# Intermediate x kept in SBUF over the used channels of a, its rows fetched by two DMA queues

**Profile.** One profiled execution on the slowest core, in us unless ns is written; L12 is line 12 of the kernel. 1 busy time (PEld: TensorE's weight loads), 2 busy tenths in 40 slices (PEclk: granted clock), 3 DMA queues, 4 the chain that ended last, 5 costly groups with the idle time before them and its releaser, 6 DMA issues. The chain is left out here.

```text
span 1102.0 us, 18675 instructions; the slowest of 8 cores (1088.2 to 1102.0 us)
## 1 busy us (share of the span) xinstructions
PE 945.8 (86%) x5114; PEld 714.6 (65%) x5114; DVE 744.3 (68%) x1995; ACT 758.4 (69%) x1651; POOL 724.8 (66%) x774
## 2 busy tenths in 40 slices
PE   3999999999999999999999957565665656999993
PEld 1899998888888888888888822222222225888882
DVE  6887788999999999999999511111111114799997
ACT  1688789999999999999999912112121221488886
POOL 2877756888898888888898822222222234688885
PEclk8999999999999999999999977889888886999997
DMA  9577778999999999899997879999999988637743
GB/s 278 142 198 194 214 198 223 266 297 261 305 302 289 264 302 286 287 293 299 279 284 261 253 237 323 309 312 317 312 311 317 309 269 266 240 128 233 230 167 121
DMA packets 85141, 285.92 MB, mean 259 GB/s; under 512 B 9264, under 2 KB 34352, under 8 KB 75952
## 3 DMA queue, kind: packets, MB, share of 16 engines
q1 hardware_dynamic: 85040, 284.73, 84.2%
HBM read 180.88 MB, written 103.81 MB: 258 GB/s over the span
## 5 line engine op out<-in xcount | busy, mean ns | idle before, releaser
L622 POOL TENSOR_TENSOR gated_b<-linear,gate 128x512 f32<-128x512 f32 x192 | 248.3, 1293 | 95.6 <-ACT linear L565 65.4
L853 PE MATMUL ps_x<-incoming,a_turned 128*48 128x384 f32 x768 | 166.9, 579 | 104.7 <-DMA incoming<-b_scratch 104.6
L452 DVE TENSOR_TENSOR zt_low<-ps_zt,zt_high 128x512 fp32r<-128x512 f32 x288 | 197.9, 687 | 50.9 <-ACT zt_high L553 50.3
L425 DVE BATCH_NORM_STATS2 stats<-incoming 128x6 f32<-128x256 f32 x576 | 224.9, 425 | 3.3 <-DMA incoming<-z_all 3.3
L605 POOL TENSOR_TENSOR zn<-incoming,rstd 128x384 f32<-128x384 f32 x252 | 205.1, 828 | 0.0
L829 POOL TENSOR_TENSOR square_sum<-square_sum,x_square 112x384 f32<-112x384 f32 x64 | 63.8, 997 | 205.0 <-ACT x_square L819 204.7
L853 PEld LDWEIGHTS ps_x<-incoming,a_turned 128*48 128x48 f32 x768 | 60.4, 139 | 211.0 <-issue 201.4
L804 DVE TENSOR_TENSOR raw_weights<-ps_x,raw_weights 112x384 f32<-112x384 f32 x64 | 35.7, 557 | 230.8 <-ACT x_square L819 230.8
L559 ACT ACTIVATE gate<-ps_gate,bgb_col 128x512 f32<-128x512 f32 x267 | 185.5, 695 | 7.4 <-PE ps_gate L676 2.9
L817 ACT ACTIVATE x_out<-ps_x 112x384 f32<-112x384 f32 x64 | 31.5, 492 | 218.4 <-DMA x_scratch<-x_out 199.3
L668 PE MATMUL ps_zt<-identity,zn 128*128 128x128 f32 x1152 | 173.2, 273 | 8.9 <-POOL zn L616 8.9
(11 more groups left out here) (163 smaller groups left out, 1808.3 us busy)
## 6 DMA issues: line engine op xcount, KB each, us to landing
incoming<-z_all SPq DMA_DIRECT2D x144, 512.0 KB, 9.3
b_scratch<-gated_b SPq DMA_DIRECT2D x71, 1024.0 KB, 7.5
incoming<-b_scratch SPq DMA_DIRECT2D x122, 576.0 KB, 13.5
gate_scratch<-own_gates SPq DMA_DIRECT2D x36, 256.0 KB, 3.5
x_scratch<-x_out SPq DMA_DIRECT2D x128, 72.0 KB, 10.9
fxt<-x_scratch SPq DMA_DIRECT2D x12, 768.0 KB, 8.2
fgate<-gate_scratch SPq DMA_DIRECT2D x12, 768.0 KB, 9.5
fz<-z_rows SPq DMA_DIRECT2D x12, 768.0 KB, 10.6
```

The lines of the kernel that those rows point to most:

```text
L425: dve.bn_stats(stats[s % STATS_RING][:, ((g % STATS_G) * GT + t) // 2, :], z_tiles(g)[:, t:t + 2].rearrange("p t c -> p c t")).then_inc(me ...
L452: dve.tensor_tensor(zt_low[g % zt_ring][:], ps_zt[g % turned_ring][:], zt_high[g % zt_ring][:].bitcast(F32), ALU.subtract).then_inc(low_do ...
L622: pool.tensor_tensor(to, linear[of_pool(g) % linear_slots][:], gate[g % gate_slots][:], ALU.mult)\
L853: last = pe.matmul(ps_x[m % x_ring][e * HALF_P:e * HALF_P + R, 0:L], at[:, n, d], b_raw[d % B_RING][:, n * L:(n + 1) * L], start=n == 0, s ...
```

**Starting point.**

| | us |
|---|---|
| median of the timed runs | 1101.88 |
| the profiled execution's own time | 1103.9 |
| its span on the slowest core | 1102.0 |
| spans of the eight cores | 1088.2 to 1102.0 |
| TensorE busy | 945.8 (86%) |
| ScalarE busy | 758.4 (69%) |
| VectorE busy | 744.3 (68%) |
| GpSimd busy | 724.8 (66%) |
| DMA, share of 16 engines | 84.2% |

**Reference program.**

```python
# layer 0
z_n = layernorm(z)
a = linear(z_n, Wa, ba) * sigmoid(linear(z_n, Wga, bga))
b = linear(z_n, Wb, bb) * sigmoid(linear(z_n, Wgb, bgb))
x = einsum('bijd,bjkd->bikd', a, b)          # for each channel d: a[d] @ b[d]
x = layernorm(x)                             # over the channels
z = z + linear(x, Wo, bo) * sigmoid(linear(z_n, Wgo, bgo))
# layer 1, with pair = z
left = pair @ W_left + b_left + pair @ W_eq + b_eq
right_sum = sum(pair @ W_right + b_right, axis=2)
out = (left * right_sum * sigmoid(pair @ W_gate + b_gate)) @ W_out + b_out
result = layernorm(out + pair)
```

**Patch.** x is no longer written to DRAM. ScalarE copies each pair's product straight to `x_all` in SBUF, 96 KB per partition. The last three quarters of that tensor hold a at first, now with the channel outermost; a pair's copy lands on channels of a that have been multiplied, or on the space ahead of a, which `project` uses for its work buffers. The last stage fetches x by DMA from SBUF to SBUF: for one row of the result, the 64 even channels lie on one partition and the 64 odd ones on the partition 64 further, and each fetch takes one partition's 64 x 384 elements apart onto 64 partitions. The fetches of even channels go through SP's queue and those of odd channels through ScalarE's, four rows at a time, in a ring of two. The order of the rows over the partitions is changed (`x_place`). Chunks of z, gate and result now have two rows instead of four, the ring for the sum before the last layernorm has six slots, and stores of the result come later in SP's order.

```diff
-CR = 4
+PAIRS = D // PAIR
+X_HEAD = PAIRS * L - D * LB * ROWS_OWN
+CR = 2
 CT = CR * LB
 CRING = 3
+SUM_RING = 6
+X_ROWS = 4
+X_RING = 2
+STORE_LAG = 6
+X_STEP = 4
+def x_place(n):
+    return n % (ROWS_OWN // X_STEP) * X_STEP + n // (ROWS_OWN // X_STEP)
...
+        x_all = sb("x_over_a", [P, PAIRS * L])
+        x_head = x_all[:, 0:X_HEAD]
+        at = x_all[:, X_HEAD:].rearrange("p (d n i) -> p d n i", d=D, n=LB)
-            at = shorter.enter_context(nc.sbuf_tensor("a_turned", [P, LB, D, ROWS_OWN], F32))
...
@@ project
-                    dve.tensor_tensor(at[:, u % LB, :, u // LB], own_bank(u)[:, 0:D], own_gates[h % OWN_SLOTS][:, u % GT, 0:D],
+                    dve.tensor_tensor(at[:, :, u % LB, x_place(u // LB)], own_bank(u)[:, 0:D], own_gates[h % OWN_SLOTS][:, u % GT, 0:D],
...
@@ triangle
-        x_out = [sb(f"x_out{k}", [PAIR_P, L]) for k in range(out_ring)]
+        x_out = [x_all[0:PAIR_P, m * L:(m + 1) * L] for m in range(PAIRS)]
...
-            def store(m):
-                sp.wait_ge(x_copied, m + 1)
-                for e in range(PAIR):
-                    sp.dma_start(x_view[PAIR * m + e], x_out[m % out_ring][e * HALF_P:e * HALF_P + R])\
-                        .then_inc(x_stored[m % out_ring], 16)
...
-            for d in range(B_EARLY, B_RING):
+            for d in range(B_EARLY, D):
                 load_b(d)
...
                 act.wait_ge(x_multiplied, PAIR * (m + 1))
-                wait(act, x_stored[m % out_ring], (m // out_ring) * 16 * PAIR)
-                act.activation(x_out[m % out_ring][:], ps_x[m % x_ring][0:PAIR_P, 0:L], ACT.Identity).then_inc(x_copied, 1)
+                act.activation(x_out[m], ps_x[m % x_ring][0:PAIR_P, 0:L], ACT.Identity)
...
@@ finish
-        xt = sbs("fxt", [D, CR * L], CRING)
-        s_sum = sbs("s_sum", [P, CT, D], CRING)
+        xt = sbs("fxt", [D, X_ROWS, L], X_RING)
+        s_sum = sbs("s_sum", [P, CT, D], SUM_RING)
...
+        def load_x(engine, e, c):
+
+            wait(engine, q_ready, (c - X_RING + 1) * X_ROWS)
+            x_rows = x_all.rearrange("p (m k) -> p m k", k=L)
+            for n in range(c * X_ROWS, (c + 1) * X_ROWS):
+                at = e * HALF_P + x_place(n)
+                engine.dma_start(xt[c % X_RING][e:D:PAIR, n % X_ROWS], x_rows[at:at + 1])\
+                    .then_inc(x_loaded[c % X_RING], 16)
...
-                wait(sp, q_ready, left)
-                sp.dma_start(xt[k][:], x_dram[:, c * CR * L:(c + 1) * CR * L]).then_inc(x_loaded[k], 16)
                 wait(sp, y_part_ready, left)
-                sp.dma_start(gate0[k][:], gate0_view[c]).then_inc(gate0_loaded[k], 16)
+                sp.dma_start(gate0[k][:], gate0_view[:, c * CT:(c + 1) * CT]).then_inc(gate0_loaded[k], 16)
...
+            load_x(sp, 0, 0)
             for c in range(CRING):
                 load(c)
-            for c in range(chunks + 2):
+                if c + 1 < X_RING:
+                    load_x(sp, 0, c + 1)
+            for c in range(chunks + STORE_LAG):
                 if c + CRING < chunks:
                     load(c + CRING)
-                if 0 <= c - 2 < chunks - 1:
-                    store(c - 2)
+                if (c + 1) % (X_ROWS // CR) == 0:
+                    n = (c + 1) // (X_ROWS // CR) - 1 + X_RING
+                    if n < ROWS_OWN // X_ROWS:
+                        load_x(sp, 0, n)
+                if 0 <= c - STORE_LAG < chunks - 1:
+                    store(c - STORE_LAG)
...
+            for c in range(X_RING):
+                load_x(act, 1, c)
             for r in range(steps):
+                c = r // X_ROWS - 1 + X_RING
+                if r >= X_ROWS and r % X_ROWS == 0 and c < ROWS_OWN // X_ROWS:
+                    load_x(act, 1, c)
                 step(r)
```

More of the change, by code:

```diff
@@ L112, in scratch @@
         return nc.dram_tensor(name, (D, size + PAD), F32, kind="Internal").ap()[:, 0:size]
-    b_dram, x_dram = scratch("b_scratch", TOKENS), scratch("x_scratch", TOKENS_OWN)
-    gate0_dram = nc.dram_tensor("gate0_scratch", z_rows.shape, F32, kind="Internal").ap()
+    b_dram = scratch("b_scratch", TOKENS)
+    gate0_dram = nc.dram_tensor("gate0_scratch", (P, TOKENS_OWN // P, D), F32, kind="Internal").ap()
     with ExitStack() as ctx:
@@ L126, in bass_pair_layers @@
         }
-        for n, outputs in (("own", OWN), ("own_b", OF_B), ("b", OF_B)):
-            const[n + "_high"] = sb(n + "_high", [D, len(outputs) * D], F32R)
-            const[n + "_low"] = sb(n + "_low", [D, len(outputs) * D], F32R)
         for n in ("Wo", "Wle"):
@@ L149, in bass_pair_layers @@
         x_sum = raw["weights"][0:PAIR_P, 0:L // D].rearrange("p a b -> p (a b)")
-        square_sum = sb("square_sum", [PAIR_P, L])
+        square_sum = raw["weights"][0:PAIR_P, L // D:2 * L // D].rearrange("p a b -> p (a b)")
+        x_all = sb("x_over_a", [P, PAIRS * L])
+        x_head = x_all[:, 0:X_HEAD]
+        at = x_all[:, X_HEAD:].rearrange("p (d n i) -> p d n i", d=D, n=LB)
         with ExitStack() as shorter:
-            at = shorter.enter_context(nc.sbuf_tensor("a_turned", [P, LB, D, ROWS_OWN], F32))
+            for n, outputs in (("own", OWN), ("own_b", OF_B), ("b", OF_B)):
+                for part in ("_high", "_low"):
+                    const[n + part] = shorter.enter_context(nc.sbuf_tensor(n + part, [D, len(outputs) * D], F32R))
             incoming = shorter.enter_context(nc.sbuf_tensor("incoming", [P, LOAD_RING * LOAD_G * GT * D], F32))
@@ L156, in bass_pair_layers @@
             project(nc, z_all, b_dram, gate0_dram, {"weights": weights, "columns": columns, "rows": rows},
-                    raw, const, at, incoming, b_loaded)
-            triangle(nc, at, incoming, b_loaded, b_dram, x_dram, x_sum, square_sum)
-        finish(nc, z_rows, gate0_dram, x_dram, x_sum, square_sum, out, const)
+                    raw, const, at, x_head, incoming, b_loaded)
+            triangle(nc, at, x_all, incoming, b_loaded, b_dram, x_sum, square_sum)
+        finish(nc, z_rows, gate0_dram, x_all, x_sum, square_sum, out, const)
 OWN, OF_B = ("Wa", "Wga", "Wgo"), ("Wb", "Wgb")
@@ L166, with project @@
 ROWS_SIZE = sum(copies for _, copies in ROWS) * D
-def project(nc, z_all, b_dram, gate0_dram, given, raw, const, at, incoming, b_loaded):
+def project(nc, z_all, b_dram, gate0_dram, given, raw, const, at, x_head, incoming, b_loaded):
     batch = BATCH_G * GROUP
@@ L200, in project @@
         rstd = [sb(f"rstd{k}", [P, tiles]) for k in range(STATS_RING)]
-        zn = [sb(f"zn{k}", [P, GT, D]) for k in range(zn_ring)]
+        places = (x_head[:, k * GROUP:(k + 1) * GROUP] for k in range(X_HEAD // GROUP))
+        zn = [next(places).rearrange("p (t d) -> p t d", d=D) for _ in range(zn_ring)]
         zt_high = [sb(f"zt_high{k}", [D, GROUP], F32R) for k in range(zt_ring)]
         zt_low = [sb(f"zt_low{k}", [D, GROUP], F32R) for k in range(zt_ring)]
-        gate = [sb(f"gate{k}", [D, GROUP]) for k in range(gate_slots)]
-        linear = [sb(f"linear{k}", [D, GROUP]) for k in range(linear_slots)]
+        gate = [next(places) for _ in range(gate_slots)]
+        linear = [next(places) for _ in range(linear_slots)]
         own_gates = [sb(f"own_gates{k}", [P, GT, 2 * D]) for k in range(OWN_SLOTS)]
@@ L359, in store_gate0 @@
                 tile = h * GT
-                sp.dma_start(gate0_dram[tile // CT][:, tile % CT:tile % CT + GT], own_gates[h % OWN_SLOTS][:, :, D:])\
+                sp.dma_start(gate0_dram[:, tile:tile + GT], own_gates[h % OWN_SLOTS][:, :, D:])\
                     .then_inc(gate0_stored[h % OWN_SLOTS], 16)
@@ L738, in b_slot, with triangle @@
     return incoming[:, k * LB * L:(k + 1) * LB * L]
-def triangle(nc, at, incoming, b_loaded, b_dram, x_dram, x_sum, square_sum):
+def triangle(nc, at, x_all, incoming, b_loaded, b_dram, x_sum, square_sum):
     b_view = b_channels(b_dram)
-    x_view = x_dram.rearrange("d (i k) -> d i k", k=L)
-    x_ring, out_ring, pairs = 6, 3, D // PAIR
+    x_ring = 6
     R = ROWS_OWN
@@ L758, in triangle @@
         banks_cleared = sem("banks_cleared")
-        x_stored = [sem(f"x_stored{k}") for k in range(out_ring)]
         x_multiplied = sem("x_multiplied")
-        x_copied = sem("x_copied")
         x_squared = sem("x_squared")
@@ L808, in _ @@
             dve.wait_ge(sums_cleared, 2)
-            for m in range(pairs):
+            for m in range(PAIRS):
                 add(m)
@@ L852, in multiply @@
                         d = PAIR * m + e
-                        last = pe.matmul(ps_x[m % x_ring][e * HALF_P:e * HALF_P + R, 0:L], at[:, n, d],
+                        last = pe.matmul(ps_x[m % x_ring][e * HALF_P:e * HALF_P + R, 0:L], at[:, d, n],
                                          b_raw[d % B_RING][:, n * L:(n + 1) * L], start=n == 0, stop=n == LB - 1)
@@ L858, in _, with finish @@
             pe.wait_ge(banks_cleared, x_ring)
-            for m in range(pairs):
+            for m in range(PAIRS):
                 multiply(m)
```

(22 more changed lines are left out.)

**Predicted.** The prediction took DMA to bound the multiplication and TensorE to be busy throughout the last stage; 1101.9 - 30.6 (stores) - 3 (tail) - 1 (first loads) + 3 (ScalarE's issues) = 1070 us, range 1057 to 1108.

**Effect.** Run time went up by 4.4%.

The changed kernel takes 1149.14 us (median of four runs, 1146.56 to 1150.51) against 1101.61 us for the kernel before on the same chips: ratio 1.0441, 95% interval 1.0425 to 1.0457. It is 4.4% slower, where 1070 us had been forecast, with 1057 to 1108 as the range.

A forecast was written before the change was run, and what follows sets the result against it.

The forecast's parts named there:

- the multiplication is bound by DMA: From about 640 to 906 us, DMA engines full: share 1.00 at 308 GB/s, TensorE busy 158 of 254 us.
- taking out the stores brings 30.6 us: In the multiplication, 128 stores of 72 KB, 9.4 MB, at 308 GB/s come off whole: 30.6 us.
- 3 for the tail: After the multiplication's last pair, copies to 908.66 and next loads only at 911.36 us: 3 us gained, with ScalarE's store waits.
- 1 for smaller first loads: Start of the last stage: smaller first loads may give 1 or 2 us; the sum takes 1.
- The 78 MB: Bytes the forecast gave to the multiplication stage, 9.4 MB of them the stores taken out.
- TensorE did not become a bound: Multiplication: 64 pairs need 137 to 243 us on TensorE, the loads alone about 235, so no new bound.
- this pace: Last stage: a row's two 96 KB fetches done within the 3.26 us that TensorE gives it (137 us over 42 rows).
- ScalarE's 48 issues: Last stage: fetch issues on ScalarE, busy 99 of 137 us, the only cost if queues keep pace: perhaps 3 us.
- the rest of the sum: The forecast's other terms: 1101.9 less 30.6 (stores), 3 (tail) and 1 (first loads).
- The way to slower: Last stage: single partition read at 19 GB/s, 5.1 us per fetch, 48 take 245 us, not 157; about 1155 us.
- The chances: For the whole kernel: faster 0.77, within 0.2% 0.04, slower 0.19.

**Why the prediction was wrong.**

The measured outcome, 4.4% slower, has one main cause: in the last stage ScalarE computes and also issues the fetches of the odd channels, four in a row, and the later issues of such a burst hold it while the earlier fetches drain. A fetch that reads all its 64 pieces from a single SBUF partition drains slowly: a packet kept a DMA engine busy for 0.18 us on average, and for 0.06 us when the pieces came from 64 partitions. So a burst of four lasted 5.1 to 7.5 us, with TensorE, VectorE and GpSimd standing behind it. ScalarE lost 58.3 us in ten such waits, and the loop over the rows took 234.5 us instead of 154.8. A part of that is TensorE's clock, which fell with the stands: in the body of the last stage the granted clock was 0.83 instead of 0.98, and TensorE was busy 165 us with 880 matmuls where it had been busy 137 us with 867. By these figures some 26 us of the loss are slower matmuls, an estimate.

**That the multiplication is bound by DMA, and that taking out the stores brings 30.6 us, plus 3 for the tail and 1 for smaller first loads: right in kind, and too small.** The last stage began 39.4 us earlier. The products of the multiplication took 223.1 us instead of 262.0, which is 38.9 less and not 30.6, and the tail behind them became 2.4 us shorter. The forecast priced what remains at the old 308 GB/s. Without stores among the loads, the loads ran at 334 GB/s, where the kernel before moved 313 in the same window. (The 78 MB that the forecast gave to the stage are those of the stretch that it had read; nothing in its sum hangs on them.) TensorE did not become a bound: busy 63 of 100 us, at a clock of 0.97. The first loads were not quicker, though: the first product from x came 12.6 us after the first issue, instead of 6.6.

**"If the two queues keep this pace, only ScalarE's 48 issues cost something, perhaps 3 us": this step failed.** The loop lost 79.7 us, not 3. The issues were counted as short instructions, and ScalarE's 28% of idle time as room for them. An issue alone does last only 0.48 us. Four in a row out of one partition last 6 us, and idle time spread thinly over a loop is no room for that, because the pipeline is two rows deep on `w_out` and `yt`. With the fetches in the same bursts but reading from 64 partitions (not the elements that the row needs, so only the cost is measured) the kernel took 1089.7 us; with single partitions but one fetch per step, 1099.5 us. With both the kernel took 1066.8 us, with a row loop of 154.1 us: with slow draining and bursts both gone, ScalarE's issues cost nothing that shows, and the rest of the sum holds within a few microseconds. That this is so close to the forecast of 1070 us is in part luck, as the multiplication gave more than was forecast. The two parts are not a sum: they bring 57 and 54 us of the loop alone, and 80 together, since each alone already takes away most of the same wait.

**The way to slower, a single partition read no faster than 19 GB/s, 5.1 us per fetch one after another, 1155 us: near the time by luck, for it was another road.** It had the fetches arrive late. TensorE waited for a fetch just once, 10.4 us at the start, and four fetches of one queue drained in 9.9 to 12.0 us and not in 20. The single partition did its harm through the engine that issued. Where ScalarE was relieved, late arrival showed up in second place: 24 us of waits for fetches with one issue per step, 37 us with all fetches on SP (1119.0 us).

**The chances.** Slower had 0.19, although no trace bounded the cost of such a fetch: nothing in the kernel before fetches from one partition. That should have weighed more.

The Trainium skill, page "SBUF — State Buffer", section "Door 1: The DMA port swizzle (why [64,N] ≈ [32,N])", says that a DMA's bandwidth depends on how many of 16 ports its partitions reach, that partitions 0 to 3 share a port, that 4 to 7 are on another, and that 64 further is another port again. The runs agree in direction: with the four rows on neighbouring partitions instead of four apart, the kernel took 1235.5 us instead of 1149.1 and the loop over the rows 311.3 instead of 234.5. By the page's 27.2 GB/s per port, an estimate, a 96 KB fetch takes at least 3.6 us and four on one port 14.5 us. The traces keep to that bound: with neighbouring partitions the last piece of four fetches was through 15.8 to 25.6 us after the first was issued, and the first product from x came 18.2 us after the first issue. With partitions four apart, each fetch on a port of its own, it was 9.9 to 12.0 us, well above 3.6, so the port alone does not give the time.

The page "DMA: Bandwidth & Descriptors", section "Queues, rings and completion order", says that SP's and ScalarE's queues are rings on the same 16 engines. That all fetches on SP's queue were faster than the split (1119.0 against 1149.1 us) is in accord with it: the second queue made ScalarE stand, and brought no speed that showed.

What remains open: what exactly an issuing engine waits for. It is not the end of the earlier fetches, since 105 to 199 of 256 pieces were still under way when a burst's last issue ended. No run varied how many fetches or pieces may be under way; shown is only that the wait grows where they drain more slowly. Nor was it tested how much SP's fetches, issued at about the same time, lengthen ScalarE's; with all fetches on SP's queue its issues were long too, 1.25 us on average against 0.48 alone.

**What to carry to other kernels.**

Look at the duration of DMA issues on a queue whose engine also computes: here an issue lasted 0.48 us alone, 0.62 us in a row behind fetches that drained fast, and up to 4.2 us behind fetches that drained slowly. If a computing engine must issue transfers, let it issue one at a time between its steps; that alone turned a ratio of 1.044 into 0.995 here. Before planning a transfer from SBUF to SBUF, count the partitions that it reads from at the same time, and not only its bytes.

**What the runs showed of the hardware that was not expected.**

- From 700 to 800 us, amid the loads of b, the DMA moved 334 GB/s with no stores among the loads, and 313 with stores that were about 12% of the stage's bytes, with the DMA engines full in both.
- Four fetches of 96 KB held their issuer 2.4 to 3.8 us (64 source partitions), 5.1 to 7.5 us (one partition each, four apart) and 6.6 to 20.2 us (neighbouring partitions). In the second case the fourth issue was mostly the long one, and it ended while 105 to 199 of the 256 pieces were still under way.
- After TensorE had stood about 5 us its granted clock was 0.50, which was 1.00 ahead of it: a pair of matmuls took 1.63 us after it, 0.81 before. Over the row loop the clock was 0.83 against 0.98 before the change, which lengthens the loss beyond the stand itself.
